# One-core attention kernel: the latent outputs' transposes, the absorbs, the weight loads and the swaps at other steps of the loop

**Profiler page.** The page is one execution under the profiler, slowest core; times in us unless marked ns, Lnnn a source line. Parts: engine busy times, 40 slices in busy tenths (PEclk is TensorE's granted clock), DMA queues, the critical chain, the costliest instruction groups (busy, mean ns, idle before and its releaser), DMA issues. The chain is left out here.

```text
span 546.6 us, 12552 instructions
## 1 busy us (share of the span) xinstructions
PE 489.3 (90%) x3984; PEld 381.6 (70%) x3984; DVE 402.8 (74%) x1158; ACT 359.4 (66%) x1049; POOL 369.4 (68%) x316
## 2 busy tenths in 40 slices
PE   4878989998999989998999899999999999899754
PEld 3666767766786768677876777678767876777543
DVE  5997776478677767786777777777776777677775
ACT  3542385477777866786678767876787778677720
POOL 0645757457777867777777786878687867677084
PEclk9999899998999999999999999999999999999887
DMA  7640076368977886678757875797678756975663
GB/s 292 190 121 5 2 137 119 64 115 175 173 116 139 161 177 129 127 160 179 140 118 164 174 142 122 159 181 137 124 156 192 140 115 128 180 126 109 100 204 134
DMA packets 197681, 76.91 MB, mean 141 GB/s; under 512 B 172816, under 2 KB 189840, under 8 KB 197520
## 3 DMA queue, kind: packets, MB, share of 16 engines
q1 hardware_dynamic: 197216, 75.54, 66.6%
q10 hardware_dynamic: 432, 1.00, 0.5%
HBM read 24.60 MB, written 2.10 MB: 49 GB/s over the span
## 5 line engine op out<-in xcount | busy, mean ns | idle before, releaser
L1053 DVE CUSTOM_DVE_ANT_0 bank<-bank,mask 128x128 f32<-128x128 f32 (+3 forms) x256 | 126.8, 496 | 98.9 <-PE bank L507 98.8
L672 ACT ACTIVATE bank<-bank,nmax 128x128 f32<-128x128 f32 (+3 forms) x256 | 128.8, 503 | 43.2 <-DVE nmax L1053 42.8
L812 POOL TENSOR_TENSOR ql<-q,qh 128x512 fp32r<-128x512 f32 x64 | 82.3, 1286 | 89.1 <-ACT qh L665 89.0
L1061 DVE SCALAR_TENSOR_TENSOR probsHL<-bank,probsHL 128x128 f16<-128x128 f32 (+3 forms) x256 | 124.1, 485 | 6.2 <-ACT probsHL L682 4.8
L521 PEld LDWEIGHTS bank<-ch,probsT 128*128 128x128 f16 x1280 | 74.3, 99 | 62.5 <-issue 41.3
L682 ACT ACTIVATE probsHL<-bank 128x128 f16<-128x128 f32 (+3 forms) x256 | 112.7, 440 | 0.0
L521 PE MATMUL bank<-ch,probsT 128*128 128x64 f16 x1280 | 100.4, 196 | 8.5 <-DMA probsT<-probsHL 8.2
L507 PE MATMUL bank<-kTh,qh 128*128 128x128 f32 (+3 forms) x256 | 101.1, 395 | 5.9 <-DVE probsHL L1061 4.3
L786 POOL TENSOR_TENSOR q<-q,CQ 64x512 f32<-64x512 f32 x60 | 77.2, 1287 | 25.8 <-DMA qs<-q 21.1
L645 ACT ACTIVATE q<-bank 128x512 f32<-128x512 f32 x60 | 36.0, 600 | 77.0 <-PE bank L426 76.9
L521 PE MATMUL bank<-cl,probsT 128*128 128x64 f16 x640 | 83.5, 194 | 0.0
(11 more groups left out here) (124 smaller groups left out, 922.9 us busy)
## 6 DMA issues: line engine op xcount, KB each, us to landing
Wbuf<-in_wp SPq DMA_DIRECT2D x64, 144.0 KB, 3.1
qs<-q SPq DMA_DIRECT2D x120, 64.0 KB, 2.3
Wbuf<-in_wp SPq DMA_DIRECT2D x64, 112.0 KB, 2.7
xin<-in_x SPq DMA_DIRECT2D x8, 256.0 KB, 4.6
probsT<-probsHL SPq DMA_TRANSPOSE x128, 4.0
Wbuf<-in_x SPq DMA_DIRECT2D x1, 2048.0 KB, 9.8
out<-acc SPq DMA_DIRECT2D x8, 256.0 KB, 2.0
Wbuf<-in_wb SPq DMA_DIRECT2D x1, 1024.0 KB, 8.6
```

What stands on the lines that cost most here:

```text
L672: act.activation(sBank[n % 4][:, 0:w], sBank[n % 4][:, 0:w], ACT.Exp, bias=nmax[:, n % 8:n % 8 + 1], scale=-1.0, accum_out=sums[:, (u // 2 ...
L812: pool.tensor_tensor(ql[u % 4][:, :], q32[u % AHEAD][:, :], qh[u % 4][:, :].bitcast(f32), ALU.subtract)\
L1053: dve.tensor_tensor_reduce(sBank[n % 4][:, 0:w], sBank[n % 4][:, 0:w], mask[:, S - w:S], 1.0, -MASKED, ALU.add, ALU.min, nmax[:, n % 8:n % ...
L1061: dve.scalar_tensor_tensor(out=dst[:, f + w:f + 2 * w], in0=sBank[n % 4][:, 0:w], scalar=PS, in1=dst[:, f:f + w], op0=ALU.mult, op1=ALU.su ...
```

**Starting point.**

- Time, median of 3 runs: 549.27 us (548.73 to 549.64)
- Profiled execution, its time and span: 548.39 us, 546.6 us
- PE busy: 489.3 us (90%)
- VectorE, ScalarE, GpSimd busy: 402.8, 359.4, 369.4 us
- TensorE's granted clock, mean: 0.981
- Transposes of probabilities, issue to landing: 4.0 us (median of 128)
- Swap transfers, issue to landing: 2.3 us (median of 120)

**Task.**

```python
xn = _layernorm(x)
q = _rms_norm(x @ wq_a.T, q_norm_w) @ wq_b.T          # low rank 192; 128 + 64 per head
q_nope, q_pe = q[..., :QK_NOPE], q[..., QK_NOPE:]
q_pe = _apply_rope(q_pe, cos, sin)
kv = x @ wkv_a.T                                      # latent 64 + 64 for rope
kv_up = _rms_norm(kv_c, kv_norm_w) @ wkv_b.T
scores = (q_nope . k_nope + q_pe . k_pe) * scale      # causal
out = softmax(scores) @ v
s = out.reshape(b, s, NH * V_DIM) @ wo.T
g = _silu(base + lora_out)                            # top 2 of 8 experts
return x + s * g
```

**Modification.** It moves work between steps and neither adds nor drops any. The latent transposes go from step 5 to step 6 of every 8. The absorb of a pair goes from step 0 of the pair before it to step 12 of the pair before that one. Some output products move by one step or three. A pair's weights are loaded in quarters 7 to 10 steps after the absorb or merge that used their buffer, instead of 3 to 6. The swap of a query is queued on SyncE one step later, behind the next probabilities' transpose. GpSimd's split of the rope weights of an absorb stands behind the rope of that step instead of ahead of it.

```diff
--- before.py
+++ after.py
@@ -58,6 +58,7 @@
 GV = 2
 LEAD, LAG = 3, 4
 PIECES = 4
+LOAD_LAG = 7
 NB = 4
 CONSTS = 8
 
@@ -73,13 +74,15 @@
 
 def fillers(it, s):
 
-    pair, uu, qt = it * GP + s // 16, (s % 16) // 4, s % 4
+    pair, qt = it * GP + s // 16, s % 4
     out = []
-    if uu == 0 and qt == 0 and pair + 1 < NP:
-        out.append(("A", pair + 1))
+    if it == 0 and s == 0:
+        out.append(("A", 1))
+    if s % 16 == 12 and pair + 2 < NP:
+        out.append(("A", pair + 2))
     if qt == 3 and UPI * it + s // 4 + AHEAD < NU:
         out.append(("q", UPI * it + s // 4 + AHEAD))
-    if s % 8 == 5 and OPI * it + s // 8 >= 1:
+    if s % 8 == 6 and OPI * it + s // 8 >= 1:
         out.append(("OT", OPI * it + s // 8 - 1))
     if s in (4, 6) and it == 0:
         out.append(("HT", s // 2 - 2))
@@ -94,7 +97,7 @@
 
 AHEAD = 4
 FFN_STEPS = [8, 9, 10, 12, 14, 17, 18, 20]
-OUT_STEPS = [1, 4, 8, 10, 12, 14, 18, 20]
+OUT_STEPS = [1, 4, 8, 9, 10, 13, 17, 20]
 M_STEPS = [24, 26]
 SWAP = [i ^ 1 for i in range(32)]
 START = [("A", 0), ("q", 0), ("q", 1), ("q", 2), ("q", 3)]
@@ -327,11 +330,11 @@
             for n in range(NN):
                 if n % 2 == 0:
                     transpose_probs(n // 2)
-                for kind, p in fillers(n // SPI, n % SPI):
+                for kind, p in fillers((n - 1) // SPI, (n - 1) % SPI) if n else ():
                     if kind == "q":
                         swap(p)
                 for j in range(PIECES):
-                    g = n - 3 - j
+                    g = n - LOAD_LAG - j
                     for kind, p in fillers(g // SPI, g % SPI) if g >= 0 else ():
                         if kind in ("A", "M") and p + 2 < NP:
                             if j == 0:
@@ -853,14 +856,14 @@
             finish_rope(3)
 
             def step(it, k, s):
-                for kind, i in fillers(k, s):
-                    if kind == "A":
-                        rope_weights(it, i)
                 if k == 0 and s in (1, 4):
                     low_query(it, 2 + s // 4)
                 for kind, i in fillers(k, s - 1) if s else fillers(k - 1, SPI - 1) if k else ():
                     if kind == "q":
                         rope(it, i)
+                for kind, i in fillers(k, s):
+                    if kind == "A":
+                        rope_weights(it, i)
 
             for s in range(SPI):
                 step(0, 0, s)
```

**Outcome.** New time over old: 1.0588, so slower.

The changed kernel takes **581.18 us** (median of 4 runs, 580.18 to 585.23) against 549.35 us: ratio 1.0588, 95% interval 1.0557 to 1.0619, so 32 us slower. The profiled execution took 580.45 us with a span of 578.7 us.

The account below looks back on a forecast made before the run. The prediction took TensorE as the loop's pacing engine, busy 51.6 of each 55 us, with only its remaining idle time on the path. Sum: 549.3 - 10 - 2 + 4 = 541; predicted 541.5 us, range 535 to 550.

Parts of the forecast that it names:

- The latent transposes one step later end the wait for osb: TensorE before the output transposes: eight osb waits averaging 1.3 us should nearly go, 10 us gained.
- GpSimd's split keeps its place: GpSimd's subtraction making QWl stays behind ql, so most of that wait stays; perhaps 0.2 us an iteration, 2 us gained.
- Later swaps and adjacent fillers: Fillers from step 8 to 15 return some wait on banks, and later swaps some: 4 us taken back.
- "slower" case: Late swap delays GpSimd's q 1.4 us; half of 64 units lose 0.7 us at ScalarE: 559 us, chance slower 0.13.
- Weight loads off the path: Loads of "A" keep their steps and those of "M" come four steps later, off the path; no time counted.

**Why the prediction was wrong.**

**The main cause.** The late swap makes the kernel slower. One line of SyncE's order, which queues the swap of a query's rope half behind the next transpose of probabilities, costs 26.8 us in the kernel before (575.93 us) and 28.7 us in the changed one (581.18 against 552.5 us with the line put back). The forecast, 541.5 us, took later swaps together with eight adjacent fillers at 4 us. The rest of the change costs 3.4 us together, 0.65% (0.43% to 0.86%), where the forecast had a gain.

**How it gets to the end.** SyncE's transfers go out in the order of its program, and the transpose ahead of the swap waits for VectorE's low probabilities, so the swap waits too: the one of step 27 was issued 3.7 us after its query had been copied, where before it went 0.2 us after (copy ended at 236.86, swap at 237.04). The Trainium skill says where such a wait is made, in DMA: Bandwidth & Descriptors, section Anatomy of one DMA — SWDGE (gpsimd) path, of DMA engines in general: any semaphore wait happens on the issuing sequencer before dispatch. The trace agrees: VectorE's low probabilities ended at 369.54, the transpose went out at 369.55 and the swap behind it at 369.83. GpSimd then waits for the swaps, in all 69.4 us against 21.1. What stands behind the rope in GpSimd's order comes late: in the changed kernel that is QWl, the low half of a pair's query weights, for which TensorE waits 25.0 us in the loop instead of 5.1. With GpSimd's split of the rope weights moved ahead of the rope that wait was gone, and the kernel took 557.26 us with the late swap and 543.88 us without it. So 13 us of the late swap's cost do not need QWl, and about 15 of the 28.7 us went through it. In the kernel before, the same late swap raised ScalarE's wait for q from 10.2 to 43.7 us and TensorE's wait for the low probabilities from 4.3 to 17.1 us, but the QWl wait only to 8.0 us; that its loss goes mostly through ScalarE is read from these waits and was not isolated.

**The clock takes a part.** After a recorded wait of 1.97 us TensorE's granted clock was 0.50 (1.2 GHz) for some 3 us, and a matmul of 512 columns took 0.63 us against 0.39 to 0.40. Six such stretches stand in the loop of the changed kernel, each at the end of a wait for QWl, and they lengthen it by 9 us in the profiled execution, as the same stretches of the loop at the full clock show. With the swap put back no part of the loop ran at the lower clock. The late swap alone in the kernel before lost its 26.8 us without any of it.

**Step by step.**
- *The latent transposes one step later end the wait for osb, the normalised latent outputs, worth 10 us:* the wait went (10.9 to 1.9 us with the transposes and output products moved in the kernel before), the 10 us did not come: that kernel took 551.17 us, 1.0035 of before (1.001 to 1.006). This term of the sum was wrong: in the same stretch of the loop TensorE waited for VectorE's low probabilities instead, 11.1 us in the loop against 2.7.
- *GpSimd's split keeps its place, so most of the QWl wait stays and 2 us are gained:* the order was read rightly, the size was not. With the swap at its own step the path from the query of step 11 to QWl did shorten, from 12.3 to 11.4 us, that of step 27 not at all (10.7 us). But the absorb's matmuls, 0.7 to 0.8 us, had left the stretches that end in this wait, so the wait grew to 15.8 us instead of 5.1, and the stretches hardly changed: 7.2 us from step 15 to 19 and 7.2 us from step 31 to 3, against 7.4 and 7.4 before. With the split made earlier they took 5.8 and 5.7 us and the kernel 543.88 us. So a gain of 5.8 us exists in this order of work, where the forecast had 8, and QWl held it; it needed an edit that the change does not have.
- *Later swaps and adjacent fillers give back 4 us together:* this is the step that failed. The swaps alone give back 27 to 29 us. The prediction had the start of the mechanism, a swap issued 3.6 us later, and priced it as its "slower" case at 559 us with a chance of 0.13. It followed one query, that of step 11, into ScalarE's order alone, where q comes 1.4 us later with 0.6 us to spare. For that query the 0.8 us left over is near what the runs show: 11.4 us from the copy to QWl with the swap at its own step, 12.3 us with the late one. It did not follow that delay on to QWl, nor ask about the other query that has a QWl behind it, that of step 27: there it is 10.7 us with the swap at its own step and 12.4 us with the late one. TensorE was waiting for QWl already, so both delays lengthen the loop: the stretch from step 15 to 19 from 7.2 to 8.1 us and the one from step 31 to 3 from 7.2 to 8.9, and with the lower clock behind some waits the next from 6.5 to 8.1. The waits for QWl were taken for a fixed 0.6 us, when they meant that TensorE had no slack there.
- *Weight loads off the path:* with the swap back and the split first, all of them at their changed steps, the kernel is faster than before. They were not tried alone, so a small cost of theirs is not excluded.

**What stays open.** Most of the 3.4 us that the changed kernel loses with only the swap put back is not in the steady loop, whose period is that of before (55.7 against 55.5 us). It arises in the second iteration: TensorE's query of step 3 starts there at 136.7 us (before 136.4), that of step 19 at 167.9 us (before 165.2), and five iterations on the difference is 2.4 us, much the same. Which of the moved steps does that was not tried. That the absorbs' leaving is what let the QWl wait grow is read from the stretches; no run moves the absorbs alone. By which way the late swap costs 13 us when QWl does not hang on it is open as well: ScalarE's wait for q is then 68.6 us, but no run isolates it.

**What to carry to other kernels.**

On a queue that issues in order, a short transfer behind one that waits for another engine takes over that engine's lateness: price it not by its own slack but by that of the tightest consumer behind it, and an operation for which another engine already waits has none. If a wait on the busiest engine is removed, look for the wait that it meets next; here the osb wait gave way to one for the probabilities in the same stretch, as long as the first, and the time did not fall. Before fillers that share banks in turn are moved, count how many steps lie between a filler and the second one after it: one step instead of two cost 10.5 us.

**What the runs showed of the hardware.**

TensorE waits of nearly equal length ended differently. After 1.50 us of waiting at 198.35 the granted clock fell to 0.50 for some 3 us and the query four steps on started 8.1 us later; after 1.59 us of waiting at 320.49, in the same stretch of another iteration, the matmuls ran at full clock and that query started 6.5 us later. Waits of 1.89 to 2.18 us went both ways too. In the time of this kernel a wait can so cost 1.6 us more than its own length.
